# An audio tower kernel on one core: its 18 steps as one run without loop and barriers, attention products in alternating column halves, the row maximum negated where it is taken

**Profile.** One profiled execution on the slowest core, in us unless ns is written; L12 is line 12 of the kernel. 1 busy time (PEld: TensorE's weight loads), 2 busy tenths in 40 slices (PEclk: granted clock), 3 DMA queues, 4 the chain that ended last, 5 costly groups with the idle time before them and its releaser, 6 DMA issues. The chain is left out here.

```text
span 2811.9 us, 28248 instructions
## 1 busy us (share of the span) xinstructions
PE 2493.0 (89%) x8396; PEld 1364.8 (49%) x8396; DVE 2261.3 (80%) x2250; ACT 1798.3 (64%) x3275; POOL 1748.2 (62%) x852
## 2 busy tenths in 40 slices
PE   5879799899989899898999979899899979999675
PEld 3534354454545355454544545454455535455233
DVE  4169597988979599897979869897987969799794
ACT  1364586867677576766758656675867658675552
POOL 0057485766758566685757558575766847576582
PEclk7879799999989899898999989899998979899887
DMA  3035243434434343453434345343434524253450
GB/s 124 0 109 126 64 118 92 131 77 126 117 85 121 87 113 84 117 121 82 120 95 121 75 115 125 82 120 90 126 74 120 122 68 122 72 137 89 114 127 16
DMA packets 160436, 282.92 MB, mean 101 GB/s; under 512 B 18113, under 2 KB 159105, under 8 KB 159506
## 3 DMA queue, kind: packets, MB, share of 16 engines
q1 hardware_dynamic: 151426, 271.78, 37.5%
q10 hardware_dynamic: 8848, 9.22, 1.1%
HBM read 271.71 MB, written 9.22 MB: 100 GB/s over the span
## 5 line engine op out<-in xcount | busy, mean ns | idle before, releaser
L561 POOL TENSOR_TENSOR work<-du,b_rows 128x1000 f32<-128x1000 f32 x512 | 1193.7, 2354 | 130.5 <-PE y_acc L827 69.5
L827 PE MATMUL y_acc<-work,ident 128*128 128x500 f32 x2048 | 999.7, 625 | 43.2 <-POOL work L573 23.8
L1011 DVE TENSOR_TENSOR_SCAN decay<-decay,work 128x1000 f32<-128x1000 f32 x384 | 855.2, 2234 | 60.1 <-ACT decay L649 31.9
L649 ACT ACTIVATE decay<-delta,neg_a 128x500 f32<-128x500 f32 x1024 | 647.7, 672 | 279.0 <-DVE work L1020 243.0
L827 PEld LDWEIGHTS y_acc<-work,ident 128*128 128x128 f32 x2048 | 399.5, 203 | 483.3 <-issue 406.2
L573 POOL TENSOR_TENSOR work<-work,c_rows 128x1000 f32<-128x1000 f32 x128 | 296.0, 2313 | 304.8 <-DVE work L1011 304.8
L1020 DVE TENSOR_TENSOR work<-decay,c_rows 128x1000 f32<-128x1000 f32 x384 | 455.9, 1194 | 6.2
L1011 DVE TENSOR_TENSOR_SCAN work<-decay,work 128x1000 f32<-128x1000 f32 x128 | 286.1, 2235 | 33.2 <-ACT decay L649 32.9
L702 ACT ACTIVATE region_pre<-ring,neg_max 125x125 f32<-125x125 f32 x256 | 89.6, 366 | 275.4 <-DVE neg_max L1150 238.2
L968 PE MATMUL ring<-region_pre,w_in 128*128 128x500 f32 x512 | 232.7, 599 | 31.2 <-ACT gate L754 30.5
L948 PE MATMUL ring<-h,w_f 128*128 128x500 f32 x512 | 232.3, 595 | 1.9 <-ACT h L726 0.7
(11 more groups left out here) (147 smaller groups left out, 2964.8 us busy)
## 6 DMA issues: line engine op xcount, KB each, us to landing
b_rows<-bc_scratch SPq DMA_DIRECT2D x512, 250.0 KB, 3.6
c_rows<-bc_scratch SPq DMA_DIRECT2D x512, 250.0 KB, 4.1
out<-h ACTq DMA_DIRECT2D x16, 500.0 KB
region_mlp<-in_f_nat SPq DMA_DIRECT2D x1, 1024.0 KB
work<-in_up SPq DMA_DIRECT2D x1, 1024.0 KB, 9.6
work<-in_down SPq DMA_DIRECT2D x1, 1024.0 KB, 11.7
region_pre<-in_f_t SPq DMA_DIRECT2D x1, 1024.0 KB, 12.2
w_f<-in_f SPq DMA_DIRECT2D x1, 1024.0 KB, 12.2
```

Of the source, the lines that this page charges most:

```text
L561: nc.gpsimd.tensor_tensor(work[:, f % W_SLOTS], du[:, HT * h:HT * h + HT, :], b_rows[:, f % B_SLOTS].unsqueeze(1).to_broadcast([P, HT, T]) ...
L649: ins_ = nc.scalar.activation(decay[:, f % DA_SLOTS, m * T:(m + 1) * T], delta[:, HT * h + m], ACT.Exp, scale=neg_a[:, HT * h + m, n:n + 1])
L827: ins_ = nc.tensor.matmul(y_acc[m][:, 0:T], ident[:, :], work[:, (past[s_term] + j) % W_SLOTS, m], start=(j % NS == 0), stop=last, skip_gr ...
L1011: nc.vector.tensor_tensor_scan(w if j in POOL_READS else a, a, w, 0.0, ALU.mult, ALU.add).then_inc(s_state, 1)
```

**Starting point.**

| | before |
|---|---|
| median of 3 executions | 2828.19 us (2817.54 to 2836.44) |
| the profiled execution, its own time | 2813.81 us |
| span of that execution in the profile | 2811.9 us |
| TensorE (PE) busy, matmul | 2493.0 us, 89% |
| VectorE (DVE) busy | 2261.3 us, 80% |
| ScalarE (ACT) busy | 1798.3 us, 64% |
| GpSimd (POOL) busy | 1748.2 us, 62% |
| mean granted TensorE clock | 0.909 of full speed |
| instructions | 28248 |

**Computes.**

```python
h = tok(x)                           # embedding, attention, feed-forward
h = h + ssm(layernorm(h))            # Mamba-like block with a scan over the 125 tokens
h = h + ternary_ffn(layernorm(h))    # RMS norm, weights of -1, 0, 1, exact gelu

# in tok, where the change acts:
scores = jnp.einsum('bhsk,bhtk->bhst', q, k) / jnp.sqrt(jnp.float32(D_K))
attn = jax.nn.softmax(scores, axis=-1)
o = jnp.einsum('bhst,bhtk->bhsk', attn, v)
```

**Modification.** The loop and the three calls become one call with 18 steps; the slices of input and output that were found from the loop's counter are constants. The semaphores run on through all steps. In the attention products (`pv`) the loop over the two column halves of TensorE (outputs in partitions 0 to 63 or 64 to 127) goes from outermost to innermost, with the same products. The maximum of the scores is written negated by the reduction itself, and the instruction that scaled and negated it is gone; the factor 1/8 of the scores moves into the weights and the positional term of q, which are made once in the setup.

```diff
                 for m in range(4):
-                    nc.vector.tensor_scalar(pos_qk[:, m, :], setup[0][:, m * S:(m + 1) * S], cols[:, 5 + m:6 + m], None,
-                                            ALU.add)
-                nc.vector.tensor_copy(w_qk[:, :], setup[1][0:PATCH, :])
+                    nc.vector.tensor_scalar(pos_qk[:, m, :], setup[0][:, m * S:(m + 1) * S], cols[:, 5 + m:6 + m],
+                                            DK ** -0.5 if m < KD else 1.0, ALU.add, ALU.mult)
+                nc.vector.tensor_scalar(w_qk[:, 0:D], setup[1][0:PATCH, 0:D], DK ** -0.5, None, ALU.mult)
+                nc.vector.tensor_copy(w_qk[:, D:2 * D], setup[1][0:PATCH, D:2 * D])
...
                                 ins_ = nc.scalar.activation(probs[:, i % 2, q], bank(nth, "score", i)[0:S, q * S:(q + 1) * S],
-                                                            ACT.Exp, bias=neg_max[:, i % 2, q:q + 1], scale=DK ** -0.5,
+                                                            ACT.Exp, bias=neg_max[:, i % 2, q:q + 1],
                                                             accum_out=row_sum[:, i % 2, q:q + 1])
...
-                            for odd in range(2):
-                                for hh in range(2):
-                                    for b in range(2):
+                            for hh in range(2):
+                                for b in range(2):
+                                    for odd in range(2):
...
-                            if past[s_nmax] + i >= 1:
-                                dve.wait_ge(s_nmax, past[s_nmax] + i)
-                            link(nc.vector.tensor_reduce(row_max[:, :],
-                                                         bank(nth, "score", i)[0:S, 0:T].rearrange("p (q t) -> p q t", q=4),
-                                                         AX.X, ALU.max))
-                            nc.vector.tensor_scalar(neg_max[:, i % 2, :], row_max[:, :], -DK ** -0.5, None,
-                                                    ALU.mult).then_inc(s_nmax, 1)
+                            nc.vector.tensor_reduce(neg_max[:, i % 2, :],
+                                                    bank(nth, "score", i)[0:S, 0:T].rearrange("p (q t) -> p q t", q=4),
+                                                    AX.X, ALU.max, negate=True).then_inc(s_nmax, 1)
...
-        run_of_steps((1, False, False, True, x_g[0], None), (0, True, False, True, x_g[1], None))
-
-        with nc.Fori(0, (GROUPS - 4) // 4) as i:
-
-            run_of_steps(*[(n % 2, True, True, True, x_g[bass.ds(4 * i + (n + 1), 1)],
-                            out_g[bass.ds(4 * i + (n - 1), 1)]) for n in range(1, 5)])
-        run_of_steps((1, True, True, True, x_g[GROUPS - 2], out_g[GROUPS - 4]),
-                     (0, True, True, True, x_g[GROUPS - 1], out_g[GROUPS - 3]),
+        run_of_steps((1, False, False, True, x_g[0], None), (0, True, False, True, x_g[1], None),
+                     *[(n % 2, True, True, True, x_g[n + 1], out_g[n - 1]) for n in range(1, GROUPS - 1)],
                      (1, True, True, False, None, out_g[GROUPS - 2]), (0, False, True, False, None, out_g[GROUPS - 1]))
```

More of the change, by code:

```diff
@@ L182, in build @@
         sumsq = sb("sumsq", [P, T])
-        row_max = sb("row_max", [S, 4])
         neg_max = sb("neg_max", [S, 2, 4])
```

**Effect.** The kernel now needs 3.4% less time.

| | before | after |
|---|---|---|
| median | 2828.32 us (2817.54 to 2836.44, 4 runs) | 2734.94 us (2717.42 to 2742.62, 4 runs) |
| ratio after / before | | 0.9655, 95% interval 0.9626 to 0.9683 |
| profiled execution, its own time and span | 2813.81, 2811.9 us | 2733.35, 2731.6 us |
| TensorE busy | 2493.0 us | 2462.6 us |
| VectorE busy | 2261.3 us | 2217.7 us |

The spans of the two profiles differ by 80.3 us. TensorE is busy 30.4 us less, and idle (span less busy) 269.0 us where it was 318.9 us.

What follows compares the result with a forecast made beforehand. No single engine was taken to bound a step: TensorE (89% busy) and VectorE (80%) pass the chain between them, and barriers stop running ahead. 2828 - 40 (barriers) - 17 (row maximum) - 5 (column halves) = 2766 us, range 2735 to 2795.

Steps and rivals of the forecast that it cites:

- the sum itself: Whole kernel: savings of 40 us for barriers, 17 for row maximum and 5 for column halves, subtracted from 2828, give 2766 us.
- Barriers, 4 x 10 us: Between steps: all four barriers lie on the path and each costs 10.0 us, so 40 us go.
- 14 us lost behind a barrier: From du on GpSimd to the first square root: 35.4 us behind the barrier, 21.4 without; some 4 won back by step end.
- Row maximum, half of 33.6 us, 17 us: VectorE, ahead of scan and softmax: removed instruction was busy 33.6 us; half counted, as part meets other waits in the ring.
- Column halves, 5 us: TensorE's pv, 32 times 1.56 us: neighbours in opposite halves may overlap, but softmax and evictions hide most; 5 us saved.
- The rival that straight code is fetched slower: 18 steps of straight code hold up an engine each step, about 2946 us; called unlikely, 0.03 for slower by over 1%.

**Why the prediction was too small.**

It forecast 2766 us (62 us less) in a range from 2735 to 2795; measured were 2734.94, 93 us less, and 97 by the ratio to the kernel before (0.9655). The direction was right, the size was a third too small, and the time lies at the very bottom of the range, 0.06 us under it.

**The main cause of the gain.** The four barriers between steps are gone. In the traces the four periods that had one shrank from a mean of 172.1 to 156.8 us: 61 of the 80 us between the two spans. With the barriers put back into the new kernel, its steps written out and both small edits kept, it took 2779.1 us (ratio 0.9844): the barriers are worth 53 us there, 44 by the medians. The other 44 us are what the two small edits gave in that kernel with barriers (including some 6 us, at most 12, for the missing loop), though each edit alone gave 9 and 15 us.

**The step that failed** is the sum itself, 2828 - 40 - 17 - 5: three savings added as if each were the same whatever the other two do. The three parts alone gave 32, 9 and 15 us, 56 in all and near the forecast's 62, but together they gave 97. Two of the terms changed with their surroundings: the barriers were worth 32 us alone and 53 us with both small edits in place, the two small edits 24 us as the sum of each alone and 65 us in the run without barriers (2787.7 to 2734.9 us by the medians). The 32 us are known to 11 us either way and the 53 to some 18, so the barriers' own growth is only just clear; the surplus of the whole, 40 us, is clear.

**Behind the 40 us beyond the parts** stands, at least in part, a stall that no line of the diff touches. A subtraction on VectorE (0.66 us) was held by GpSimd instructions: for up to 2.9 us in the kernel before, and for up to 8.6 us once the barriers alone were gone, with ScalarE and TensorE standing behind it. With the barriers gone and the new row maximum, replacing it by an instruction with one operand took the kernel from 2783.0 to 2708.8 us, 68 us by the ratios. In the whole change the same replacement gave 14 us by the medians and 5 by the ratios, which isn't clear of noise. So the whole change has little left of a stall that takes back much of the gain when the new order of pv is missing.

**Barriers, 4 x 10 us: near for the barriers alone, too small in the whole.** Removed alone, with the loop, they gave 32 us (22 to 43): the periods behind a barrier shrank by 9 us each, but the ten others grew by 17 us in all, and in two of them a subtraction took 6.8 and 8.6 us (the latter's period was 170.7 us). With both small edits in place the four periods shrank by 13.8 us each, from 170.6 to 156.8: the forecast counted 14 us lost behind a barrier and took 4 off as won back by the end of the step, and in the whole change that deduction did not hold. The loop's own part is small: written out with its barriers kept the kernel took 2814.1 us beside 2822.1.

**Row maximum, half of 33.6 us, 17 us: too much for it alone.** Alone it gave 9 us (1 to 17). The mechanism was half seen: the removed instruction was long where GpSimd was at work (1.80 us for 4 elements), and that was read as a cost of this instruction only. The same holds for other VectorE instructions, and the costliest, the subtractions with a mean of 928 ns against a shortest of 660, was not looked at.

**Column halves, 5 us: the overlap was right, the worth was not.** The 16 matmul passes of one set of products went from 1.56 to 1.08 us, 16 us in all. Alone this gave 15 us (7 to 23), so softmax and evictions hid none of it that can be seen; with the other two parts in place it is worth 55 us (48 by the medians, 2783.0 to 2734.9); with the subtractions replaced nothing (2708.8 us without it, 2720.9 with it). A term whose worth goes from nothing to some 50 us with its surroundings is no term of a sum.

The rival that straight code is fetched slower (2946 us) did not come about; the kernel written out with its barriers was not slower than the loop.

**What stays open.** Why the two small edits together put the subtractions at a better place is read from traces, not shown by moving them. And the kernel before, with only its subtractions replaced, was not run, so how much of its 2828 us, and of the 40 us beyond the parts, they are isn't known. The whole change was measured in another group of runs than its parts; each was set against the kernel before beside it, and the whole change with the subtractions replaced (0.9639) makes it unlikely that its 0.9655 is an accident of one chip.

**What to carry to other kernels.**

Where VectorE and GpSimd both work from SBUF, look for VectorE instructions whose mean is far above their shortest: their stall depends on where they fall, so small edits elsewhere turn it on or off, and gains don't add. Take the stall away first (another form, or one operand from PSUM: here the instruction that combines ring, in PSUM, with pos_v took 679 to 693 ns in all 32 instances of every trace looked at, most of them beside GpSimd work), and then measure the small edits. A barrier in a pipelined kernel costs its drain, the loads that can't be issued ahead of it, and the stretch in which TensorE works at its lower level after standing; here 8 us each when only they were removed, and 13 us each with both small edits in place.

**What the runs showed of the hardware.**

**Some VectorE instructions are held by GpSimd, at times by a whole row of its instructions.** The subtraction of two SBUF operands took 0.66 to 8.83 us. Those of 2.8 us ended 0.5 us behind the first GpSimd instruction that began with them; the longest ended 0.5 us behind the fourth of a row. The Trainium skill, on the page "SBUF — State Buffer", section "Who interferes with whom", says that a VectorE instruction with two SBUF inputs contends with a GpSimd instruction that reads SBUF, that the one issued second blocks until the first is finished, and that a tensor_reduce never contends on trn2. The reduction agrees: 657 to 675 ns in all 128. The length of the longest blocks does not: they lasted over four GpSimd instructions, not one. What sets them apart from the short ones no run here shows. And not every form with two SBUF inputs was held: the multiply with c_rows (two SBUF operands, f32) took 1162 to 1201 ns in all of its 384 instances in the kernel before, though 269 of them began while a GpSimd instruction ran. What sets these two forms apart no run here shows either.

**Matmuls in opposite column halves overlap in part.** 16 passes of 125 columns, 64 wide, went from 1.56 to 1.08 us by their order alone. The Trainium skill, "TensorE: Matmul & The Clock Gate", Part 3, has small matmuls in distinct column groups running concurrently; the trace agrees in kind, with a factor of 1.44 for two halves.

**TensorE's clock after a stop.** Behind a barrier (8 us of standing) the granted clock was 0.50 for 10 us, and behind the 7.26 us wait for a gelu, in the run with the new row maximum, it was 0.50 too (554.6 to 559.9 us), and a sum took 3.54 us instead of 1.84. So a stall costs TensorE more than its own length.
